# A two-batch attention and quantised feed-forward block on eight cores: loads at the batch boundary in sequence, the first x sums moved forward, one bias load moved back, and a new order for the last three tiles

### What is the reference?

```python
# x: (16, 4096, 1024); W1..W4, weight: (1024, 1024)
Q = x @ W1 + b1;  K = x @ W2 + b2;  V = x @ W3 + b3
attn = softmax(einsum('bse,bte->bst', Q, K) / 32, axis=-1)
x = layernorm(x + einsum('bst,bte->bse', attn, V) @ W4 + b4)
w_scale = mean(abs(weight)) + 1e-8
w_quant = clip(round(weight / w_scale), -1, 1)
a_scale = max(abs(x), axis=-1, keepdims=True) + 1e-8
a_quant = round(clip(x / a_scale * 127, -128, 127))
x = layernorm(x + (a_quant @ w_quant.T) * (w_scale * a_scale / 127))
```

### What does the change do?

It has five parts. The load of b4 into `bob` moves from the program's head to behind the store of A. In batch 0 the four sums for chunks 2 and 3 are made between the evacuations of chunk 1 instead of after them. At the batch boundary ScalarE evacuates the first three passes of `proj_q(1, 0)` before the second layernorm's rstd of tile 30, and each x chunk from 3 on waits for the landing of the chunk before it. In the last batch TensorE does the last attention product before the FFNs of tiles 61 and 62, those two go to PSUM banks of their own, 15 matmuls on a scratch tile follow, and the FFN of tile 63 comes in two halves of its contraction; tile 63 is quantised, transposed, normalised and stored in halves. The VectorE loop is cut into helper functions, whose order within the 32 rounds is as before.

```diff
...
+        aqT62, aqT63 = (Pb[:, 1024:2048].rearrange("p (c m) -> p c m", c=8),
+                        Pb[:, 0:1024].rearrange("p (c m) -> p c m", c=8))
+        x1L, qL = scor[:, 0:D], scor[:, D:2 * D]
         b2rep = aqT
...
+            def last_ffns():
+                ffn(B * NST - 3)
+                e.wait_ge(s_ev, B * NST * 4)
+                e.wait_ge(o_ev, B * NST * 2)
+                e.wait_ge(aqt_ld, 16 * (B * NST - 1))
+                for h in range(2):
+                    for c in range(8):
+                        mm = e.matmul(ps[:, h, :], aqT62[:, c, :],
+                                      wqT[:, c, h * TBW:(h + 1) * TBW],
+                                      start=(c == 0), stop=(c == 7))
+                    mm.then_inc(ffn_mm, 1)
+                e.wait_ge(negm_dv, B * NST)
+                for _ in range(15):
+                    e.matmul(ps[:, 4, :], junk[:, 0:128], junk[:, 0:TBW], start=True,
+                             stop=True, skip_group_check=True)
+                for cq in range(2):
+                    e.wait_ge(aqh_ld[cq], 16)
+                    for h in range(2):
+                        for c in range(4 * cq, 4 * cq + 4):
+                            mm = e.matmul(ps[:, 2 + h, :], aqT63[:, c, :],
+                                          wqT[:, c, h * TBW:(h + 1) * TBW],
+                                          start=(c == 0), stop=(c == 7),
+                                          skip_group_check=True)
+                        if cq == 1:
+                            mm.then_inc(ffn_mm, 1)
 
...
+                if b + 1 == B:
+                    attend(T0 + 31)
+                    last_ffns()
+                    break
...
+                    if k == 1 and fb >= 4:
+                        x_sums(0, 0, fb - 4)
...
+            def last_quant():
+                Q = B * NST - 1
...
+                for h in range(2):
+                    hs = slice(h * TBW, (h + 1) * TBW)
+                    step(e.tensor_scalar(out=qL[:, hs], in0=attn[:, hs],
+                                         scalar1=col(s2 + 33), scalar2=col(s2 + 63),
+                                         op0=MUL, op1=ADD))
+                    e.wait_ge(v_step, steps[0])
...
+                    e.tensor_scalar(out=aqb[:, hs], in0=qL[:, hs], scalar1=-C1,
+                                    scalar2=-128.0, op0=ADD,
+                                    op1=MAXO).then_inc(aqh_dv, 1)

+            def last_f():
+                L = B * NST - 1
+                f_scale(L)
+                for F, k in ((L - 2, 6), (L - 1, 0)):
+                    s3, x1f = 64 * (F % 2), x1b[F % 2]
+                    e.wait_ge(ffn_mm, (F + 1) * 2)
+                    e.wait_ge(x1_ac, F + 1)
+                    e.wait_ge(v_step, steps[0])
+                    e.scalar_tensor_tensor(out=x1f[:], in0=ps[:, k:k + 2, :],
+                                           scalar=col(s3 + (35 if F == L - 2 else 34)),
+                                           op0=MUL, in1=x1f[:], op1=ADD).then_inc(f_ev, 1)
+                    e.wait_ge(f_ev, F + 1)
+                    step(e.bn_stats(out=col(s3 + 36, 6), in_=x1f[:, 0:512]))
+                    step(e.bn_stats(out=col(s3 + 42, 6), in_=x1f[:, 512:1024]))
+                    e.wait_ge(v_step, steps[0])
+                    e.bn_aggr(out=col(s3 + 48, 2), in_=col(s3 + 36, 12)).then_inc(bn2_dv, 1)
+                for F in (L - 2, L - 1):
+                    s3 = 64 * (F % 2)
+                    e.wait_ge(rstd2_ac, F + 1)
+                    e.scalar_tensor_tensor(out=col(s3 + 53), in0=col(s3 + 48),
+                                           scalar=-1.0, op0=MUL, in1=col(s3 + 52),
+                                           op1=MUL).then_inc(out_dv, 1)
+                s3 = 64 * (L % 2)
+                e.wait_ge(x1_ac, L + 1)
+                for h in range(2):
+                    hs = slice(h * TBW, (h + 1) * TBW)
+                    e.wait_ge(ffn_mm, L * 2 + h + 1)
+                    e.scalar_tensor_tensor(out=x1L[:, hs], in0=ps[:, 2 + h, :],
+                                           scalar=col(s3 + 34), op0=MUL,
+                                           in1=x1L[:, hs], op1=ADD).then_inc(f_ev, 1)
+                    e.wait_ge(f_ev, L + h + 1)
+                    step(e.bn_stats(out=col(s3 + 6 * h, 6), in_=x1L[:, hs]))
...
+                e.tensor_scalar(out=x1L[:, 0:TBW], in0=x1L[:, 0:TBW],
+                                scalar1=col(s3 + 15), scalar2=col(s3 + 16), op0=MUL,
+                                op1=ADD).then_inc(out_dv, 1)
...
-                for which in range(4):
-                    x_sums(b, 0, which)
+                if b > 0:
+                    for which in range(4):
+                        x_sums(b, 0, which)
                 a_sums(b, 3)
...
                 if b == 0:
+                    e.wait_ge(b4_ld, 16)
                     for h in range(2):
...
+                else:
+                    quant(T0 + 30)
...
+                    attn_out(T0 + 31, True)
+                    norm1(T0 + 31)
+                    last_quant()
+                    last_f()
...
+            def last_tiles():
+                L = B * NST - 1
...
+                e.wait_ge(nmr_dv, L + 1)
+                e.wait_ge(exp_ac, L + 1)
+                e.activation(out=x1L, in_=attn[:], func=AF.Identity,
+                             scale=col(s2 + 28), bias=col(s2 + 29)).then_inc(x1_ac, 1)
+                norm2(L - 2)
+                norm2(L - 1)
+                for F in (L - 2, L - 1):
+                    s3, x1f = 64 * (F % 2), x1b[F % 2]
+                    e.wait_ge(rstd2_ac, F + 1)
+                    e.wait_ge(out_dv, F + 1)
+                    e.activation(out=x1f[:], in_=x1f[:], func=AF.Identity,
+                                 scale=col(s3 + 52),
+                                 bias=col(s3 + 53)).then_inc(o62_ac, 1)
...
+                e.activation(out=x1L[:, TBW:D], in_=x1L[:, TBW:D], func=AF.Identity,
+                             scale=col(s2 + 15), bias=col(s2 + 16)).then_inc(o62_ac, 1)
+                e.wait_ge(o62_ac, 3)
+                e.dma_start(out=out[L * 128:(L + 1) * 128, TBW:D],
+                            in_=x1L[:, TBW:D]).then_inc(last_st, 16)
...
                 norm1(T0 + 31)
+                if b + 1 < B:
+                    q_out(0, 0, 3)
                 norm2(T0 + 30)
                 if b + 1 < B:
-                    q_out(0)
+                    q_out(0, 3, 8)
                 norm2(T0 + 31)
                 if b + 1 < B:
-                    q_out(1)
+                    q_out(1, 0, 8)
                     for g in range(NWG):
...
                         e.wait_ge(s_mm, ((b + 1) * NST - 1) * 8 + k + 1)
                         if k == 2:
                             e.wait_ge(aqt_ld, 16 * ((b + 1) * NST - 1))
-                        if 3 <= k < 6:
-                            e.wait_ge(p_mm, (b + 1) * NPG + (k - 3) * 6 + 4)
-                        elif k >= 6:
-                            e.wait_ge(w_mm, 14 * (b + 1) * NWG + (k - 6) * 6 + 8)
+                        elif k == 4:
+                            e.wait_ge(aqt_ld, 16 * (b + 1) * NST)
+                        elif k == 6:
+                            e.wait_ge(w_mm, 14 * (b + 1) * NWG + 4)
+                        if k >= 3:
+                            e.wait_ge(x_ld[k - 1], 16 * (b + 2))
                         x_load(b + 1, k)
...
-            for dst, src in ((b1f, b1h), (b2f, b2h), (b3f, b3h), (bob, b4h)):
+            for dst, src in ((b1f, b1h), (b2f, b2h), (b3f, b3h)):
                 e.dma_start(out=dst[:], in_=src).then_inc(const_ld, 16)
             e.wait_ge(fold_ev, 8)
             e.wait_ge(fodd_ev, 8)
             e.dma_start(out=abh, in_=A[:].rearrange("p c o -> p (c o)")).then_inc(a_st, 16)
+            e.dma_start(out=bob[:], in_=b4h).then_inc(b4_ld, 16)
...
+            def last_tiles():
+                L = B * NST - 1
+                e.wait_ge(aq_dv, L)
+                for q in range(4):
+                    e.wait_ge(pt_ld[q], 16 * (L + 1))
+                e.dma_start_transpose(out=aqT62, in_=aqb[:]).then_inc(aqt_ld, 16)
+                for h in range(2):
+                    e.wait_ge(aqh_dv, h + 1)
+                    e.dma_start_transpose(out=aqT63[:, 4 * h:4 * h + 4, :],
+                                          in_=aqb[:, h * TBW:(h + 1) * TBW]
+                                          ).then_inc(aqh_ld[h], 16)
+                for F in (L - 2, L - 1):
+                    e.wait_ge(o62_ac, F - L + 3)
+                    e.dma_start(out=out[F * 128:(F + 1) * 128, :],
+                                in_=x1b[F % 2][:]).then_inc(o_st[F % 2], 16)
+                e.wait_ge(out_dv, L + 2)
+                e.dma_start(out=out[L * 128:(L + 1) * 128, 0:TBW],
+                            in_=x1L[:, 0:TBW]).then_inc(o_st[L % 2], 16)
```

(270 more changed lines are left out.)

137 lines of the change are left out of this document (1 added, 136 removed).

### Where does the old version spend its time?

One profiled execution on the slowest core, in us unless ns is written; L12 is line 12 of the kernel. 1 busy time (PEld: TensorE's weight loads), 2 busy tenths in 40 slices (PEclk: granted clock), 3 DMA queues, 4 the chain that ended last, 5 costly groups with the idle time before them and its releaser, 6 DMA issues.

```text
span 2535.1 us, 33344 instructions; the slowest of 8 cores (2530.8 to 2535.1 us)
## 1 busy us (share of the span) xinstructions
PE 2484.1 (98%) x11530; PEld 1123.2 (44%) x11530; DVE 1507.8 (59%) x3098; ACT 449.6 (18%) x555; POOL 117.3 (5%) x162
## 2 busy tenths in 40 slices
PE   7999999999999999999999999999999999999997
PEld 3444444444444444444444444444444444444443
DVE  2744556666666666666666435666666666666666
ACT  1121021121111122211121002111111111111111
POOL 2000000000000000000000000000000000000000
PEclk9999999999999999999999999999999999999998
DMA  9943133433333333333576102333333333333332
GB/s 159 186 127 106 56 82 84 84 83 84 83 84 84 84 84 84 84 87 84 118 164 155 59 1 54 84 87 88 86 87 87 89 90 84 84 84 84 84 80 63
DMA packets 403974, 229.23 MB, mean 90 GB/s; under 512 B 342752, under 2 KB 377568, under 8 KB 403296
## 3 DMA queue, kind: packets, MB, share of 16 engines
q1 hardware_dynamic: 367344, 149.48, 25.6%
q0 software_dynamic: 36320, 75.51, 13.6%
q10 hardware_dynamic: 144, 2.10, 0.2%
HBM read 113.78 MB, written 54.53 MB: 66 GB/s over the span
## 4 chain that ended last, share of the span: by engine, by line
PE 95%; DMA 2%; DVE 1%; issue 1%; ACT 1%; POOL 0%; DVEq 0%; ACTq 0%; POOLq 0%; SPq 0%
PE ps L337 35%; PE ps L311 34%; PE ps L297 9%; PE ps L324 9%; PE ps L224 5%; PE ps L207 2%; PE ps L360 1%; DMA w2s<-w2t 1%; DMA xT<-xf 1%; PE ps L169 1%; ACT Pb L821 0%; DVE scor L616 0%; PE ps L156 0%; PE ps L190 0%; PE ps L368 0%
## 5 line engine op out<-in xcount | busy, mean ns | idle before, releaser
L311 PE MATMUL ps<-xT,qtt 128*128 128x512 bf16 x4096 | 904.0, 379 | 3.7 <-DVE VP L548 1.9
L337 PE MATMUL ps<-VP,PT 128*128 128x512 bf16 x4096 | 894.5, 379 | 0.0
L311 PEld LDWEIGHTS ps<-xT,qtt 128*128 128x128 bf16 x4096 | 400.3, 98 | 488.1 <-issue 5.6
L337 PEld LDWEIGHTS ps<-VP,PT 128*128 128x128 bf16 x4096 | 400.6, 98 | 483.4
L616 DVE TENSOR_SCALAR_CACHE_REDUCE scor<-ps 128x1024 f32<-128x1024 f32 x256 | 312.8, 1223 | 326.4 <-PE ps L311 317.9
L821 ACT ACTIVATE Pb<-scor,stats 128x4096 bf16<-128x4096 f32 x64 | 237.4, 3709 | 604.1 <-DVE stats L690 604.1
L324 PE MATMUL ps<-wqT,aqT 128*128 128x512 fp8e4 x1024 | 233.4, 381 | 10.3 <-DMA aqT<-aqb 10.3
L297 PE MATMUL ps<-Wv,xT 128*128 128x512 bf16 x1024 | 221.5, 379 | 0.0
L736 DVE SCALAR_TENSOR_TENSOR attn<-ps,stats,r2b 128x512 f32<-128x512 f32 x128 | 96.1, 751 | 205.7 <-PE ps L337 194.6
L803 ACT ACTIVATE stats<-stats,epsln 128x1 f32<-128x1 f32 x64 | 18.8, 294 | 1046.4 <-DVE stats L636 1046.4
L324 PEld LDWEIGHTS ps<-wqT,aqT 128*128 128x128 bf16 x1024 | 100.5, 98 | 133.0 <-issue 13.7
(11 more groups left out here) (113 smaller groups left out, 1192.2 us busy)
## 6 DMA issues: line engine op xcount, KB each, us to landing
r2b<-xt POOLq DMA_DIRECT2D x64, 512.0 KB, 4.2
out<-x SPq DMA_DIRECT2D x64, 512.0 KB, 3.1
xT<-xf POOLq DMA_DIRECT2D x16, 1024.0 KB, 30.7
qts<-VP SPq DMA_DIRECT2D x32, 512.0 KB, 8.7
qtt<-qts POOLq DMA_DIRECT2D x64, 256.0 KB, 4.4
r2b<-wt SPq DMA_DIRECT2D x16, 512.0 KB, 3.8
PT<-Pb SPq DMA_TRANSPOSE x256, 3.2
w1s<-w1t POOLq DMA_DIRECT2D x4, 512.0 KB, 15.8
```

Of the source, the lines that this page charges most:

```text
L311: mm = e.matmul(ps[:, j % 4, :], qtt[:, i % 2, c, :], xT[:, c, j * TBW:(j + 1) * TBW], start=(c == 0), stop=(c == 7))
L337: mm = e.matmul(ps[:, 4 + h, :], PT[:, c, :], VP[:, c, h * TBW:(h + 1) * TBW], start=(c == 0), stop=(c == NST - 1))
```

### How fast was the old version?

| | us |
|---|---|
| time, median of 3 runs (lowest to highest) | 2537.0 (2536.6 to 2537.17) |
| the profiled execution: its time; span of the core shown, the slowest | 2536.69; 2535.1 |
| spans of the 8 cores | 2530.8 to 2535.1 |
| TensorE busy; VectorE; ScalarE | 2484.1 (98%); 1507.8 (59%); 449.6 (18%) |
| chain that ended last: TensorE; DMA; VectorE; ScalarE | 95%; 2%; 1%; 1% |
| DMA moved in the first two slices of 63.4 us each | 159 and 186 GB/s |
| the eight x chunks of batch 0: issued; median time to landing | 10.2 to 17.5; 66.1 |
| six x chunks (2 to 7) of batch 1: issued; time to landing (least, median, most) | 1288.78 to 1338.91; 8.2, 18.7, 24.8 |

### What was expected?

TensorE, 98% busy, was taken to bound the kernel, with gains only in its few gaps: 3.5 + 7.5 + 6 = 17 us, nothing added in the 32 rounds, giving 2520 us with a range of 2514 to 2527.

### What happened to the run time?

About level: a run takes 0.43% less time than it did.

The time is 2525.28 us, the median of 5 runs (2524.73 to 2528.75), against 2537.0; the ratio is 0.9957, with a 95% interval of 0.9941 to 0.9972. Some executions of every kernel here, the one before too, are 1.5 to 20% longer, with the cores of a die at a lower granted clock, and all times and ratios leave them out. The profiled execution took 2524.88 us, and its slowest core 2523.2.

The account below looks back on a forecast made before the run.

Parts of the forecast that it names:

- The end: Around the last attention product: it ends 2.5 us earlier with an FFN moved behind it, then 3.5 us net; 6 us.
- The boundary: Between batches: waits for the first evacuation (2.8 us) and sums of chunks 4 and 5 (5.3 us) go; 7.5 us counted.
- The start: Batch 0's first products: late b4 saves 2 us, early sums remove up to 3.2 us of waits; 3.5 us counted together.
- The way to slower that was named: Chunks still take 15 to 25 us each and queue, chunk 7 some 30 us late for its sums; about 2555 us.

### Why was the prediction right, and where it was too large?

The forecast was 2520 us from three terms, 3.5 us at the start, 7.5 at the batch boundary and 6 at the end; measured are 2525.28, in the range given. Most of the gain comes from two places. At the boundary TensorE's waits for the first evacuation (2.8 us on the slowest core) and for the operand sums of chunks 4 and 5 (5.3 us) are gone, and the stretch from the first projection of batch 1 to its V projection is 6.8 us shorter in the mean of the cores. At the end the new order of the last tiles saves 5.5 us. Put back alone, the old waits of the loads cost 2.7 us (2527.99, with an interval that overlaps that of the changed kernel) and the old order of the last tiles 5.3 us (2530.53). All three terms were too large, none by more than 1.2 us, and one effect was left out.

- **The end.** It was forecast that the last attention product ends 2.5 us earlier, since an FFN of 3.45 us moves behind it and an evacuation must be awaited, and that 3.5 us more come behind it, since VectorE works off two held-back FFN outputs ahead of the last tile. Measured are 2.2 and 3.3 us; TensorE's new wait for the evacuation is 1.1 us, and the two outputs take VectorE from 2508.27 to 2514.3 us, just ahead of tile 63. So VectorE, not TensorE, holds tile 63 up now: its FFN, 3.6 us at full clock where it took 5.2 to 6.6 before, ends 2.4 to 2.5 us before VectorE takes up its output, on every core. What the halves of tile 63 and the 15 products on the scratch tile are worth by themselves no run shows.
- **The boundary.** Chunk 5 lands at 1324 to 1334 us instead of 1346 to 1349, in time for its sums: loads that follow each other took 10 to 12 us each on the slowest core, where before they took 14 to 25. With the loads' old waits put back alone the stretch was 109.7 us, so of 113.6 to 106.8 us the early evacuations have 3.9 us and the loads in sequence 2.9. What the forecast had not seen is a new wait: chunk 3 is now in flight when tile 31's quantised rows are transposed, the transposition takes 7 to 10 us instead of 3, and the FFN waits 0.6 to 3.4 us for it, on four of the eight cores with 3.4 us at half clock. That the term came out near is in part luck: the forecast did not count either that the kernel before ran 3.4 to 6.8 us of this stretch at half clock on every core, 5.1 in the mean against 1.7 after. That is worth up to 1.7 us, an estimate that takes half of the difference, against 2.3 us in the mean for the new wait. Making chunk 3 wait for that transposition brought it back to 3.0 us, but chunk 5 then landed at 1338 to 1343 us and the stretch stayed at 106.7 us. Either way DMA, not TensorE, sets some 2.5 us there, an estimate from the mean of 106.8 us and the best core's 104.3. The Trainium skill says in "DMA: Bandwidth & Descriptors", section "Issuing engines are not separate DMA queues", that DMAs of the sync queue and of GpSimd run on the same 16 DMA engines and interleave; the trace agrees that they hold each other up, with 9.0 us beside a load in flight and 3.0 us without one, but the transposition landed 0.5 to 0.9 us behind the load on every core, which the page does not say and no run here explains.
- **The start** is the term that was furthest off for its size: 3.5 us for the late load of b4 and the early sums together. In the mean of the cores it is 2.3 us at the fold of Wv, TensorE's first work behind the projections of batch 0, and the slowest cores of the two profiles begin that fold at 157.1 and 157.4 us. The forecast named the mechanism, that chunk 3 lands a little after the sums for it are reached (at about 75 us; measured 74.5 in the mean) and VectorE then holds the evacuations back, but it still counted more than either part gives. They don't add: the first projection starts 1.7 us earlier, chunk 3 lands no earlier (74.5 us in the mean after, 75.1 before), and so the wait for it eats most of what the sums save. Where chunk 3 landed at most 22.4 us after the first projection, the next stretch, to the fold, took 101.0 to 101.8 us; where it landed 24.3 us or more after it, 103.5 to 106.5, three of those five cores with TensorE at half clock for 3.4 to 6.8 us. With b4 back at the head alone, or the sums back behind the passes alone, the fold of Wv begins at the same 153.8 and 153.9 us. With the sums made to read chunks that have landed, the stretch fell to 100.3 us on four cores, while on three others a chunk that came late took the time back, 105.2 to 105.9 us. The Trainium skill's "Perfetto Trace Analysis", section "Tensor Engine Instruction (MATMUL, LD_WEIGHTS)", calls VectorE a strict FIFO; the trace agrees, with an evacuation that starts 6.9 us after the one ahead of it, behind sums that wait.
- **What the sum left out** is that the time is that of the slowest core. The mean span fell by 14.6 us, the slowest by 11.9. The former kernel's cores lay 4.3 us apart; now they lie 9.9 apart, and the spread comes in where loads land: the first projection starts at 47.6 to 53.0 us, the stretch behind it takes 101.0 to 106.5, and the one at the boundary 104.3 to 108.8. Of the 5.3 us that the forecast was too high, this is about 2.7 and the three terms about 2.4 (17 forecast, 14.6 in the mean).

The way to slower that was named, chunks that still take 15 to 25 us each in a row, did not come about: in sequence chunks 3 to 7 took 9.1 to 15.5 us each, and chunk 7 landed at 1349 to 1359 us, earlier than before (1361 to 1366).

What stays open: why a given core's chunk 3 lands late in one execution and not in the next was not tried, nor was a load of chunk 3 at the boundary issued just behind the transposition, without waiting for it to land.

### What carries over to other kernels?

Work that is moved forward in an in-order engine moves its waits too: put it ahead of an evacuation only if its data has landed by then on the latest core. Two cures for the same late start don't add up when together they run into the same load, so take the gain of a stage from its last arrival, not from a list of removed waits. Where the slowest of several cores is timed, read the landing times on all of them: a saved wait counts only if the latest core has it too.

### What did the runs show of the hardware?

How long the DMA transposition of tile 31 at the boundary (128 x 1024 bf16, within SBUF) took went with when the converting load of chunk 3 (1 MB written) was issued. Issued 0.6 to 0.8 us ahead of the load, in the kernel before, or landed before the load was issued, where chunk 3 waited for it, it took 3.0 to 3.1 us on every core. Issued 0.4 us ahead, with the loads' old waits put back, it took 5.2 to 6.4 us. Issued 1.5 to 3.2 us behind the load, in the changed kernel, it took 6.8 to 9.8 us and landed 0.5 to 0.9 us after it.

In one and the same execution of the changed kernel, chunk 3 of batch 0 landed at 70.2 us on one core and at 78.6 us on another, though all cores run the same program.
